# Expert tiles with the gate and up weights as the stationary operand

## The diff under test

The gate and up products take 128 columns of the weights as the stationary operand and the 128 rows of the tile as the moving one, in three chunks of the inner width (128, 128 and 96). A product is 18 matmuls of 128 columns, where it was 6 of 352. The inner dimension then lies on partitions, and the three transposes of the inner result and their PSUM bank are gone. Silu and the product with it work on 384 columns; the halves of the inner result are taken from SBUF. TensorE waits ahead of each gate product for the inner result of the tile before, and VectorE ahead of writing a new inner result for the low half of the one before.

```diff
-        silu_s = take2(F)
+        silu_s = take2(NF * P)
...
-                def inner_high(t, i):
-                    act.wait_ge(s_it, t + 1)
-                    act.activation(it_hi[i % 2], i_ps[:, 0:NF * P].rearrange("p (c n) -> p c n", c=NF), ACT.Copy).then_inc(s_ith, 1)
-
-                def tile(t, i, first, last):
-                    if not first:
-                        act.wait_ge(s_in, t)
+                def inner_high(t, i, n):
+                    act.wait_ge(s_in, t + 1)
+                    if n > 1:
+                        act.wait_ge(s_dn, t - 1)
+                    act.activation(it_hi[i % 2], inter.rearrange("p (c n) -> p c n", c=NF), ACT.Copy).then_inc(s_ith, 1)
+
+                def tile(t, i, n, last):
+                    if n > 0:
+                        inner_high(t - 1, i - 1, n - 1)
                     act.wait_ge(s_gate, t + 1)
-                    act.activation(silu_s, g_ps[:, 0:F], ACT.Silu, scale=t_sc[0][:, bass.ds(t, 1)]).then_inc(s_si, 1)
-                    if not first:
-                        inner_high(t - 1, i - 1)
+                    act.activation(silu_s, g_ps[:, 0:NF * P], ACT.Silu, scale=t_sc[0][:, bass.ds(t, 1)]).then_inc(s_si, 1)
                     if not last:
                         high(t + 1, i + 1)
...
-                    dve.tensor_tensor(it_lo[i % 2], i_ps[:, 0:NF * P].rearrange("p (c n) -> p c n", c=NF), it_hi[i % 2], ALU.subtract).then_inc(s_itl, 1)
+                    dve.tensor_tensor(it_lo[i % 2], inter.rearrange("p (c n) -> p c n", c=NF), it_hi[i % 2], ALU.subtract).then_inc(s_itl, 1)
...
                     dve.wait_ge(s_si, t + 1)
                     dve.wait_ge(s_up, t + 1)
-                    dve.scalar_tensor_tensor(out=inter[:, 0:F], in0=u_ps[:, 0:F], scalar=t_sc[1][:, bass.ds(t, 1)], in1=silu_s,
+                    if n > 0:
+                        dve.wait_ge(s_itl, t)
+                    dve.scalar_tensor_tensor(out=inter, in0=u_ps[:, 0:NF * P], scalar=t_sc[1][:, bass.ds(t, 1)], in1=silu_s,
                                              op0=ALU.mult, op1=ALU.mult).then_inc(s_in, 1)
...
                 def product(ps, half, e, i):
-                    n = 0
-                    for kc in range(KC):
-                        for xh, w in ((xg_hi, 0), (xg_lo, 0), (xg_hi, 1)):
-                            mm = pe.matmul(ps[:, 0:F], xh[i % 2][:, kc, :], w_gu[:, e, kc, w, half * F:(half + 1) * F].rearrange("p a f -> p (a f)"),
-                                           start=(n == 0), stop=(n == 3 * KC - 1))
-                            n += 1
+                    for c in range(NF):
+                        first, size = half * F + c * P, min(P, F - c * P)
+                        n = 0
+                        for kc in range(KC):
+                            for xh, w in ((xg_hi, 0), (xg_lo, 0), (xg_hi, 1)):
+                                mm = pe.matmul(ps[0:size, c * P:(c + 1) * P], w_gu[:, e, kc, w, first:first + size].rearrange("p a f -> p (a f)"),
+                                               xh[i % 2][:, kc, :], start=(n == 0), stop=(n == 3 * KC - 1))
+                                n += 1
                     return mm
-
-                def inner_t(t):
-                    pe.wait_ge(s_in, t + 1)
-                    for c in range(NF):
-                        mm = pe.transpose(i_ps[:, c * P:(c + 1) * P], inter[:, c * P:(c + 1) * P], ident[:])
-                    mm.then_inc(s_it, 1)
...
                         pe.wait_ge(s_gtl, t + 1)
+                        if not (first and i == 0):
+                            pe.wait_ge(s_in, t)
                         product(g_ps, 0, e[i], i).then_inc(s_gate, 1)
-                        if not (first and i == 0):
-                            inner_t(t - 1)
```

More of the change, by code:

```diff
@@ L1369, in bass_flamingo_gated_block @@
         s_yo = [sem(f"tile_output_stored{i}") for i in range(U)]
-        s_zin = sem("inter_padding_zero")
         s_fac = sem("tile_factors_step")
@@ L1379, in bass_flamingo_gated_block @@
         s_in = sem("inter_ready")
-        s_it = sem("inter_transposed")
         s_ith = sem("inter_high_ready")
@@ L1388, in bass_flamingo_gated_block @@
         s_out = sem("out_stored")
-        x_ps, g_ps, u_ps, i_ps, y_ps = (banks[:, i, :] for i in range(5))
+        x_ps, g_ps, u_ps, y_ps = (banks[:, i, :] for i in range(4))
         with nc.Block() as block:
@@ L1450, in _ @@
                 for i in range(U):
-                    tile(i, i, i == 0, False)
+                    tile(i, i, i, False)
                 with nc.scalar.Fori(1, TF // U) as k:
                     for i in range(U):
-                        tile(k * U + i, i, False, False)
+                        tile(k * U + i, i, U, False)
                 for i in range(REST):
-                    tile(TF - REST + i, i, False, i == REST - 1)
-                inner_high(TF - 1, REST - 1)
+                    tile(TF - REST + i, i, U, i == REST - 1)
+                inner_high(TF - 1, REST - 1, U)
             @block.vector
             def _(dve):
-                dve.memset(inter, 0.0).then_inc(s_zin, 1)
-                dve.wait_ge(s_zin, 1)
                 def low(t, i):
@@ L1545, in down @@
                         for ih, w in ((it_hi, 0), (it_lo, 0), (it_hi, 1)):
-                            mm = pe.matmul(y_ps[:, 0:D], ih[i % 2][:, c, :], w_dn[:, e, w, c, :].rearrange("p a d -> p (a d)"),
+                            size = min(P, F - c * P)
+                            mm = pe.matmul(y_ps[:, 0:D], ih[i % 2][0:size, c, :], w_dn[0:size, e, w, c, :].rearrange("p a d -> p (a d)"),
                                            start=(n == 0), stop=(n == 3 * NF - 1))
@@ L1575, in tiles @@
                     if last:
-                        inner_t(TF - 1)
                         down(TF - 2, many - 2, e[many - 2], False)
```

## What the kernel has to compute

```python
def ffn(x):                       # 4096 x 256, after a layernorm
    routing = softmax(x @ gate_w.T + gate_b) + expert_bias
    topk_w, topk_idx = top_k(routing, 2)
    comb = zeros(T, E).at[arange(T)[:, None], topk_idx].add(topk_w)
    out = 0
    for e in range(8):
        g, u = split(x @ w_gate_up[e].T, 2)      # 352 columns each
        out += (silu(g) * u) @ w_down[e].T * comb[:, e:e+1]
    return out
```

## The kernel as it stood

| what | value |
|---|---|
| time, median of 3 runs (lowest to highest) | 1004.79 us (1003.4 to 1005.98) |
| profiled execution: its time, its span | 1009.61 us, 1007.4 us |
| busy share of the span: PE, PEld, DVE, ACT, POOL | 80%, 58%, 63%, 45%, 34% |
| expert tiles, by the matmuls of the experts | 702 to about 956 us of the span |
| PE busy and granted clock, 750 to 800 us | 49.34 of 50 us, 1.00 |
| PEld, DVE and ACT busy, 750 to 800 us | 38.22, 28.54 and 17.86 of 50 us |

### Profiler output for the unedited kernel

One profiled execution on the slowest core, in us unless ns is written; L12 is line 12 of the kernel. 1 busy time (PEld: TensorE's weight loads), 2 busy tenths in 40 slices (PEclk: granted clock), 3 DMA queues, 4 the chain that ended last, 5 costly groups with the idle time before them and its releaser, 6 DMA issues. The chain is left out here.

```text
span 1007.4 us, 20469 instructions
## 1 busy us (share of the span) xinstructions
PE 801.7 (80%) x6935; PEld 582.1 (58%) x6936; DVE 638.1 (63%) x1332; ACT 453.5 (45%) x1512; POOL 343.4 (34%) x447
## 2 busy tenths in 40 slices
PE   5668696997997997997996997840799999999900
PEld 4246454664765764774674674630477777777700
DVE  4768776865876786775776856434555555555525
ACT  0447453664764664674574674410233333333300
POOL 0001124633634634543543444444022323222200
PEclk9779887997998999998998998875699999999965
DMA  8702800011010010010020010013122222222149
GB/s 273 233 1 65 281 24 1 2 30 38 2 41 27 2 49 20 2 61 7 2 72 1 2 44 1 1 43 84 53 81 71 78 76 76 77 70 78 52 157 343
DMA packets 54939, 65.94 MB, mean 65 GB/s; under 512 B 5965, under 2 KB 46672, under 8 KB 54864
## 3 DMA queue, kind: packets, MB, share of 16 engines
q1 hardware_dynamic: 40048, 40.72, 13.8%
q0 software_dynamic: 6480, 16.85, 4.8%
q10 hardware_dynamic: 8336, 7.37, 2.2%
HBM read 42.69 MB, written 23.14 MB: 65 GB/s over the span
## 5 line engine op out<-in xcount | busy, mean ns | idle before, releaser
L1213 PE MATMUL banks<-xt_hi,mn 128*128 128x512 f16 x512 | 174.3, 415 | 52.1 <-DVE big L979 46.5
L1249 PE MATMUL banks<-mn,big 128*128 128x256 f16 x1536 | 187.0, 279 | 5.5 <-DVE big L979 5.5
L799 ACT ACTIVATE big<-big,nmax 128x64 f32<-128x64 f32 x512 | 170.0, 336 | 7.4 <-DVE nmax L966 7.4
L1249 PEld LDWEIGHTS banks<-mn,big 128*128 128x128 f16 x1536 | 152.2, 100 | 32.8 <-issue 3.8
L1528 PE MATMUL banks<-big 128*128 x852 | 153.3, 317 | 2.4 <-DVE big L1466 2.4
L787 ACT ACTIVATE big<-banks 128x1024 f16<-128x1024 f32 x64 | 64.8, 1013 | 161.5 <-PE banks L1213 161.5
L1415 POOL DMA_INDIRECT expert_outputs<-big x71 | 69.8, 984 | 192.2 <-DVE big L1474 192.2
L1213 PEld LDWEIGHTS banks<-xt_hi,mn 128*128 128x128 f16 x512 | 53.8, 105 | 122.1 <-DVE big L979 43.1
L729 POOL TENSOR_TENSOR big<-big,rinv 128x1024 f32<-128x1024 f32 x32 | 60.8, 1901 | 179.5 <-DVE rinv L973 172.0
L1442 ACT ACTIVATE big<-banks,t_sc 128x352 f32<-128x352 f32 x71 | 39.3, 553 | 153.2 <-PE banks L1528 153.2
L979 DVE TENSOR_TENSOR big<-banks,big 128x512 f16<-128x512 f32 x128 | 79.4, 682 | 44.6 <-ACT big L813 44.6
(11 more groups left out here) (192 smaller groups left out, 1248.5 us busy)
## 6 DMA issues: line engine op xcount, KB each, us to landing
big<-expert_rows SPq DMA_DIRECT2D x71, 129.0 KB, 2.1
big<-in_w_gu_t SPq DMA_DIRECT2D x8, 704.0 KB, 9.7
big<-expert_outputs SPq DMA_DIRECT2D x8, 512.0 KB, 14.0
big<-expert_outputs ACTq DMA_DIRECT2D x8, 512.0 KB, 14.6
x_res<-in_x SPq DMA_DIRECT2D x7, 512.0 KB, 8.4
big<-in_wq_t SPq DMA_DIRECT2D x4, 512.0 KB, 12.1
ctx_t_s<-in_ctx_t SPq DMA_DIRECT2D x8, 256.0 KB, 3.1
ctx_s<-in_ctx SPq DMA_DIRECT2D x8, 256.0 KB, 3.4
```

Source lines behind the costliest of these rows:

```text
L799: e = act.activation(one, one, ACT.Exp, bias=nmax[:, i:i + 1], accum_out=rsum[:, i:i + 1])
L1213: mm = pe.matmul(xo_ps[:, hh, :], w[:, kc, h, :], r[:, kc, :], start=(n == 0), stop=(n == 3 * KC - 1))
L1249: mm = pe.matmul(acc[:, j, :], o[:, hh, j * P:(j + 1) * P], w[:, h, :], start=(h == 0 and n == 0 and j % 2 == 0), stop=(h == H - 1 and n = ...
```

## Forecast, written ahead of the run

The prediction took the expert tiles to be bound by TensorE, at 3.32 us a tile. It summed 1005 - 3 (shorter tile, with the new wait) + 10 (instruction issue) = 1012 us, with a range of 997 to 1055.

## On the chip

Run time went up by 12.8%.

| | before | after |
|---|---|---|
| time, median of 4 runs (lowest to highest) | 1005.02 us (1003.4 to 1005.98) | 1133.19 us (1132.3 to 1136.78) |
| ratio | | 1.1284, 95% interval 1.1255 to 1.1312 |
| span of the profiled execution | 1007.4 us | 1130.9 us |
| expert tiles, first rows' transposes to the end of the last down product | 709.8 to 959.1 us | 705.3 to 1083.2 us |
| a tile in the steady part of a turn | 3.32 us | 5.00 to 5.13 us |

The change makes the kernel 12.8% slower. The expert tiles alone grow by 377.9 - 249.3 = 128.6 us; they start 4.5 us earlier, and the two together are the 124 us by which the span grew. At the pace of a steady tile, all 71 account for (5.00 - 3.32) x 71 = 119 us of it. The rest lies mostly in the first tiles of a turn, where a second expert number is loaded: by the starts of the rows' transposes three tiles there took 5.41, 5.89 and 5.63 us.

A forecast was written before the change was run, and what follows sets the result against it.

The forecast's parts named there:

- the price of issue: Gate and up weight loads, 24 register-sliced addresses a tile where there were 8: 0.1 to 0.2 us a tile, 10 us.
- a sign that the queue was near its limit: Ahead of the down product, one more register load already left weight loads standing still for 0.37 us on issue alone.
- The upper end of the range: Expert tiles: 1055 us, for a sequencer that needs 0.7 us more a tile.
- The 57 ns matmul: Gate and up products: 128 columns take about 57 ns, weight loads stay hidden, a product takes 18 x 57 ns = 1.02 us.
- The wait on the inner result: Gate product waits for the previous tile's inner result: about 3.28 us a tile, worth only 0.04 x 71 = 3 us.
- The saved transposes: Expert tiles on TensorE: three of the five transposes go, 0.32 us of a tile.

## Review

### Why the prediction was wrong in size

The prediction said slower, 1012 us with a range of 997 to 1055, and the kernel took 1133.19 us. The direction was forecast for the right reason, though with a chance of only 0.52, and the size was missed by more than ten times: 7 us more were forecast, and 128 came.

**The main cause.** Slicing the stationary weights by a register puts 24 address computations a tile into TensorE's instruction stream for gate and up, where there were 8, and shortens the matmuls behind which to hide them, from 150 to 56 ns each on the array. Each address takes 124 ns of that stream, by the starts of the register operations. The stream becomes the bound: 30 addresses with the six of the down product, the load of the next expert number (0.98 us) and 0.2 us at its end fill the tile, which takes 5.00 us in place of 3.32. With the same weights for every tile, and so no registers, the changed kernel took 1001.8 us and the kernel before 1001.36 us. With half of the gate and up addresses left out and all of the matmuls kept it took 1023.87 us.

**The step that failed** is the price of issue, "0.1 to 0.2 us a tile", or 10 us in the sum. It measured 5.00 - 3.35 = 1.65 us in a steady tile and 131 us in the kernel, by the changed kernel with and without registers. I had a count of the addresses (24 against 8) and a sign that the queue was near its limit (0.37 us of idling on issue where one more register load stood ahead of a down product), but put no duration on either. The trace of before shows two numbers for it, a duration that is too low and a step that fits. The duration is 46 ns for each of 472 register operations on the line of the two products. Sixteen more at 46 ns are 0.74 us a tile, 52 us in all, which would have moved the forecast to the edge of its range. The upper end of the range, 0.7 us more a tile, was thus set near that count instead of well above it. The one that fits is the step from one start to the next, 124 ns: the six operations of a down product start from 845.2 to 845.8 us in the kernel before. The queue was at work for about 2.84 us of a tile there, by its own instructions. Sixteen more steps make 4.8 us a tile, which gives an estimate of 1005 + (4.8 - 3.32) x 71 = 1110 us. With 9 in place of 12 addresses a product a tile took 4.13 us and the kernel 1078.73 us: of the 0.87 us saved, six steps of 124 ns are 0.74.

**What was added up as independent was a maximum.** The prediction added issue as a term to TensorE's time. To a first approximation a tile takes the longer of what the array and its waits need (3.35 us) and what the queue needs, so the first eight addresses cost nearly nothing (3.7 us in all for every register of the kernel before), and six a product cost about 0.1 us in a steady tile and 22 us in the kernel, most of it in the first two tiles of a loop turn. The next ones are paid in full. A load of the expert number that had been hidden came to light as well: 0.86 us of idling ahead of each down product. By itself it fits beside the products: with the load kept and the gate and up weights fixed the kernel took 1004.63 us. In the full queue it counts with its 0.98 us wherever it stands: moved behind the gate product, the kernel took 1137.72 us. What the changed kernel takes without the load but with its addresses was not run.

**The 57 ns matmul was right.** From matmuls of 352 and 64 columns I took 57 ns for 128 columns with a weight load each. Without registers 18 of them took 1.00 us, 56 ns each, at a granted clock of 1.00, which is the 2.4 GHz level. The Trainium skill, "TensorE: Matmul & The Clock Gate", section "Wait — 56ns, not 53.3ns?", gives 55.8 ns as the gap between back-to-back matmuls of 128 columns at that level, and the trace agrees, here with a weight load for each. The Trainium skill, "TensorE: Matmul & The Clock Gate", section "Back-to-back issue gap", gives about 81 ns as the sustained spacing of 128 columns in a stream of weight loads and matmuls. Without registers this case shows 56 ns in such a stream, so here the measurement decides. The 80 ns of the changed kernel lie near 81, but they are the addresses: 12 steps of 124 ns over 18 matmuls are 83 ns each.

**The wait on the inner result was nearly right.** I put a tile bound by it at 3.28 us, from terms that add up to 3.26. Without registers it was 3.35: VectorE's product ends and the next gate's weight loads follow 0.12 us later, with the array idle for 0.14 us. That the wait makes these 0.14 us is read from the order of the two. In the changed kernel itself it doesn't bind, as the product is ready a whole down product early.

**The saved transposes were worth what they measured**, 0.32 us a tile, and two products of 0.10 us more and the wait of 0.14 gave them back: 3.32 - 0.32 + 0.20 + 0.14 = 3.34 us. So even with issue free the layout would have gained nothing.

### What to carry to other kernels

Count what an engine's own queue has to do for each tile, and compare that with the engine's time as a maximum and not as a sum: matmuls, weight loads, register arithmetic for each different dynamic address, and register loads. Splitting a product into more and shorter matmuls under a dynamic slice raises the first and shrinks the cover for it. Look at where a register load starts relative to the matmuls around it: its lead before the change shows the reserve that there is to spend. The price of a queue's operation is the step from its start to the next one's start, 124 ns here, and not its recorded duration of 46 ns.

Idling marked "issue" shows where a full queue comes up short, not what filled it. Moving the instruction at that place gains nothing while the queue is full; taking work out of the queue does, here half of the addresses for 109 us.

### What the runs showed of the hardware

- A register operation that makes an address for TensorE is recorded with 46 ns, and the next one starts 124 ns after it. This held in the kernel before, in the changed one, and with 9 and 6 addresses a product, whether an address served one matmul or three.
- Matmuls of 128 columns with a weight load each hold 56 ns over 18 in a row, with weight loads that overlap and last 98 ns for 128 columns, and 119 to 123 ns for 96.
- The load of an expert number into a register lasted 302 ns in the median before the change and 364 ns after it, and 433 ns in the tile shown. It isn't the full queue alone that makes it longer: with 9 addresses a product, where TensorE idled ahead of the down products too, the median was 301 ns.
